# Edge ranks by six classes of tiles, with small operations moved to ScalarE

### What does this kernel compute?

```python
x = x + gnn(layernorm(x), stack([src, dst]), W1, b1, W2, b2)
x = x + ffn(layernorm(x)[None], router_w, w1, w2, w3)[0]

def conv(z, W, b):                       # twice, relu between, rows normalised after
    h = z @ W
    msg = h[src] * norm[:, None]         # norm = dis[src] * dis[dst], dis = rsqrt(degree)
    return segment_sum(msg, dst, num_segments=n) + b
```

### What does the change do?

Tile n of the window belongs to class n mod 6. Only one group of prefix products is left, over the six class sums (`class_marks`, made on VectorE in three additions); a class holds six tiles, and what earlier tiles of the same class and row hold is counted apart (`own`, `apart`, and a wider `window_sum`). `keep_prefix` runs once a block instead of six times. `codes`, `ends`, `keep_ranks`, `scale_loops` and `scale_rest` move from VectorE to ScalarE, with the register load of the window. The order of the prologue changes a little. The buffers' declarations and the prologue are left out here.

```diff
-            def prefix(b, c, first=False):
...
+            def prefix(b, first=False):
+                pe.wait_ge(classes_made, HALF * b + HALF)
+                if not first:
+                    pe.wait_ge(prefix_kept, b)
+                nc.tensor.matmul(psPrefix.rearrange("p (c t) s -> p c t s", t=2), less_upper[:],
+                                 class_marks[:, 0, :, 0:NB].rearrange("p c s t -> p c t s"), start=True, stop=True, skip_group_check=True)
+                for c in reversed(range(CLASSES - 1)):
+                    nc.tensor.matmul(psPrefix[:, c + 1:], less_ones[:],
+                                     class_marks[:, 0, c // 2, 0:NB, c % 2].unsqueeze(1).to_broadcast([P, CLASSES - 1 - c, NB]),
+                                     start=False, stop=True, skip_group_check=True)
+                nc.tensor.matmul(psPrefix, ones_b[0:1, :], cap_row[:, 0:NB].unsqueeze(1).to_broadcast([1, CLASSES, NB]),
+                                 start=False, stop=True, skip_group_check=True).then_inc(prefix_made, 1)
...
# rounds (TensorE)
-                    if bucket and q in (2, 3):
-                        prefix(d + 2, 2 * q - 2)
+                    if bucket and q == 3:
+                        prefix(d + 2)
...
-                    if bucket and q < 4:
-                        prefix(d + 2, (0, 1, 3, 5)[q])
...
# ScalarE
+            def window_of(b):
+                act.load(window_regs, window_i[0:1, bass.ds(b, 1)])
+                return bass.ds(act.snap(window_regs[0], min_val=0, max_val=TILES - WIN), WIN)
+            def codes_of(b, first=False):
+                if not first:
                     gate(act, hits_made, b)
+                window = window_of(b)
+                nc.scalar.activation(window_codes, code[:, window], ACT.Identity, bias=base_code[:, bass.ds(b, 1)]).then_inc(codes_made, 1)
+                nc.scalar.copy(window_ends, ends1[:, :, window]).then_inc(ends_now, 1)
+            def old_ranks(b):
+                nc.scalar.copy(ranks_before[:], rank1[:, window_of(b)]).then_inc(ends_now, 1)
+            def keep_ranks(b, last=False):
+                gate(act, ranks_now, b + 1)
+                nc.scalar.copy(rank1[:, window_of(b)], window_ranks).then_inc(ranks_kept, 1)
+                if not last:
+                    gate(act, ranks_kept, b + 1)
+                    old_ranks(b + 1)
...
# block_cells (ScalarE)
                 for q in range(BATCHES):
+                    if bucket and q == BATCHES - 1:
+                        codes_of(d + 3)
...
+                    if q == 1 and slots_of_next:
+                        keep_ranks(d + 1, last=not bucket)
...
-                    if bucket and q < 4:
-                        for c in ((0,), (1,), (2, 3), (4, 5))[q]:
-                            keep_prefix(d + 2, c)
+                    if bucket and q == 3:
+                        keep_prefix(d + 2)
...
# VectorE
+            def own(b):
+                v.tensor_scalar(own_codes[:], window_codes, 0.5, NB + 0.5, ALU.max, ALU.min).then_inc(marks_made, 1)
+            def classes(b):
+                gate(dve, marks_made, 2 * b + 1)
+                by_turn = marks_buf.rearrange("p (m c) s t -> p m c s t", m=TURNS)
+                v.tensor_tensor(class_marks, by_turn[:, 0:HALF], by_turn[:, HALF:], ALU.add).then_inc(classes_made, 1)
+            def classes_on(b, m):
+                gate(dve, classes_made, HALF * b + m)
+                v.tensor_tensor(class_marks[:, 0], class_marks[:, 0], class_marks[:, m], ALU.add).then_inc(classes_made, 1)
+            def apart(b):
+                gate(dve, marks_made, 2 * b + 2)
+                pad = code_pad[:]
+                earlier = bass.AP(pad.tensor, pad.offset, [pad.ap[0], [2, WIN // 2], [CLASSES, BACK], [1, 2]])
+                here = own_codes[:].rearrange("p (g t) -> p g t", t=2).unsqueeze(2).to_broadcast([P, WIN // 2, BACK, 2])
+                v.tensor_tensor(hits[:, :, 0:BACK], here, earlier, ALU.not_equal)
...
# window_sum: the sums run over BACK more columns (5 + 25 instead of 25)
...
# block_hots (VectorE)
                 if bucket:
-                    pairs(d + 2)
+                    classes(d + 2)
+                    apart(d + 2)
+                    classes_on(d + 2, 1)
                 cell_hots(d, dr, 2, 0)
+                if bucket:
+                    classes_on(d + 2, 2)
                 cell_hots(d, dr, 2, 1)
...
                     hit(d + 2)
-                    codes(d + 3, coming)
                     halve(d + 2)
                     window_sum(d + 2)
                     marks(d + 3)
+                    own(d + 3)
                 if not last:
                     cell_hots(d + 1, 1 - dr, 1, 0)
                 if bucket:
-                    rank(d + 2, window)
-                    keep_ranks(d + 2, window)
+                    rank(d + 2)
```

More of the change, by code:

```diff
@@ L77 @@
 WIN = 36
-CHUNK = 6
-CHUNKS = WIN // CHUNK
+CLASSES = 6
+TURNS = WIN // CLASSES
+HALF = TURNS // 2
+BACK = TURNS - 1
+CG = CLASSES // 2
 THIRD = WIN // 3
-assert CHUNKS * CHUNK == WIN and CHUNK % 2 == 0 and THIRD % 2 == 0 and (CHUNK + 2) * NB <= 512
+assert CLASSES * TURNS == WIN and CLASSES % 2 == 0 and TURNS % 2 == 0 and THIRD % 2 == 0 and CLASSES * NB <= 512
 NE = 8
@@ L186, in build @@
         assert SLOTS * JT * D + 3 * more_cols <= 4 * hot_cols + 3 * third_cols
-        hits = graph_buf(WIN * SC // 2, BF16).rearrange("p (g s t) -> p g s t", g=WIN // 2, t=2)
+        hits = graph_buf(WIN * (SC + BACK) // 2, BF16).rearrange("p (g s t) -> p g s t", g=WIN // 2, t=2)
         window_sums = graph_buf(WIN).rearrange("p (g t) -> p g t", t=2)
-        window_codes = graph_buf(WIN // 2, BF16)
         window_ranks = graph_buf(WIN // 2, BF16)
@@ L230, in build @@
         marks_buf = fixed_buf(WIN * SC // 2, BF16).rearrange("p (g s t) -> p g s t", g=WIN // 2, t=2)
-        pair_marks = fixed_buf(WIN // 2 * SC // 2, BF16).rearrange("p (g s) -> p g s", g=WIN // 2)
+        class_marks = fixed_buf(WIN // 2 * SC // 2, BF16).rearrange("p (m c s t) -> p m c s t", m=HALF, c=CG, t=2)
         lo_i = count_buf(TILES, I32)
@@ L259, in build @@
         iota_i = sb("iota_i", [P, P], I32)
+        code_pad = sb("code_pad", [P, BACK * CLASSES + WIN], BF16)
+        window_codes = code_pad[:, BACK * CLASSES:]
+        own_codes = sb("own_codes", [P, WIN], BF16)
+        ranks_before = sb("ranks_before", [P, WIN], BF16)
         part = sb("part", [P, 1])
@@ L280, in build @@
         xg = tiles2[:, 4 * D + 2 * ROW:4 * D + 4 * ROW].rearrange("p (r d) -> p r d", r=2)
-        near_cols = CHUNKS * (CHUNK + 2) * SC // 2
-        near = tiles2[:, 0:near_cols].bitcast(BF16).rearrange("p (c g s t) -> p c g s t", c=CHUNKS, g=CHUNK // 2 + 1, t=2)
+        near_cols = CLASSES * SC // 2
+        near = tiles2[:, 0:near_cols].bitcast(BF16).rearrange("p (c s t) -> p c s t", c=CG, t=2)
         assert near_cols <= 1200
@@ L356, in build @@
         psStart = ps[0:1, 7, 0:NBLK]
-        psPrefix = ps[:, 4, 0:(CHUNK + 2) * NB].rearrange("p (j s) -> p j s", s=NB)
+        psPrefix = ps[:, 4, 0:CLASSES * NB].rearrange("p (j s) -> p j s", s=NB)
         psSlot = ps[:, 5, 0:2 * SC].rearrange("p (q s) -> p q s", q=2)
@@ L393, in build @@
         rest_scaled = sem("rest_scaled")
+        windows_made = sem("windows_made")
         rest_made = sem("rest_made")
@@ L422, in build @@
         shifts_made = sem("shifts_made")
-        pairs_made = sem("pairs_made")
+        classes_made = sem("classes_made")
         prefix_made = sem("prefix_made")
@@ L826, in _, with keep_prefix @@
             root(2, dis_hl[0:HI, 0:LO], count_row[0:HI, :])
-            def keep_prefix(b, c, first=False):
-                gate(act, prefix_made, CHUNKS * b + (c + 1))
-                if c == 0 and not first:
-                    gate(act, hits_made, b)
-                nc.scalar.activation(near[:, c, :, 0:NB].rearrange("p g s t -> p g t s"), psPrefix.rearrange("p (g t) s -> p g t s", t=2),
+            window_regs = [act.alloc_register("act_window")]
+            def window_of(b):
[3 more added lines that the diff above has]
+                if not first:
+                    gate(act, hits_made, b)
+                window = window_of(b)
[9 more added lines that the diff above has]
+                    old_ranks(b + 1)
+            def keep_prefix(b, first=False):
+                gate(act, prefix_made, b + 1)
+                if not first:
+                    gate(act, hits_made, b)
+                nc.scalar.activation(near[:, :, 0:NB].rearrange("p c s t -> p c t s"), psPrefix.rearrange("p (c t) s -> p c t s", t=2),
                                      ACT.Relu).then_inc(prefix_kept, 1)
@@ L841, in keep_slots @@
                 nc.scalar.copy(slots[:, par], psSlot)
-                nc.scalar.copy(loops[:, bass.ds(b, 1)], psSlot[:, 0, NB:SC]).then_inc(slots_kept, 1)
+                one = bass.ds(b, 1)
+                nc.scalar.copy(loops[:, one], psSlot[:, 0, NB:SC]).then_inc(slots_kept, 1)
```

(110 more changed lines are left out.)

### What does the profiler show before the change?

One profiled execution on the slowest core, in us unless ns is written; L12 is line 12 of the kernel. 1 busy time (PEld: TensorE's weight loads), 2 busy tenths in 40 slices (PEclk: granted clock), 3 DMA queues, 4 the chain that ended last, 5 costly groups with the idle time before them and its releaser, 6 DMA issues.

```text
span 2824.7 us, 68295 instructions
## 1 busy us (share of the span) xinstructions
PE 2635.0 (93%) x21969; PEld 2150.3 (76%) x21970; DVE 1645.1 (58%) x3489; ACT 954.7 (34%) x1869; POOL 263.6 (9%) x210
## 2 busy tenths in 40 slices
PE   2884999999999999999999999994999999999998
PEld 2882788777877778777889888883777777777776
DVE  8997788888888788876233333342333333333333
ACT  1554555555555555554011111111222222222221
POOL 0000000000000000000001221032111111111111
PEclk9996999999999999999999999997999999999999
DMA  3000222222222222222677777773221212211211
GB/s 124 0 0 10 77 79 83 80 77 77 82 80 78 78 81 82 79 77 88 201 200 229 229 229 216 213 221 109 34 32 30 34 31 32 34 31 31 34 32 23
DMA packets 188128, 251.17 MB, mean 89 GB/s; under 512 B 25236, under 2 KB 184195, under 8 KB 187575
## 3 DMA queue, kind: packets, MB, share of 16 engines
q1 hardware_dynamic: 160096, 216.84, 24.4%
q0 software_dynamic: 20352, 26.26, 5.4%
q10 hardware_dynamic: 7596, 6.94, 0.7%
HBM read 131.14 MB, written 119.46 MB: 89 GB/s over the span
## 4 chain that ended last, share of the span: by engine, by line
PE 67%; DVE 18%; issue 10%; DVEq 2%; ACT 1%; DMA 1%; SPq 0%; POOLq 0%; ACTq 0%
PE ps L1149 24%; PE ps L1333 17%; PE ps L1350 10%; DVE late L1624 5%; PE ps L1119 3%; PE ps L1342 2%; DVE hid L1576 2%; PE ps L1131 2%; DVE late L1582 2%; DVE late L1611 2%; PE ps L1166 2%; PE ps L1109 1%; DVE w L1493 1%; PE ps L1103 1%; DVE late L1588 1%
## 5 line engine op out<-in xcount | busy, mean ns | idle before, releaser
L1149 PE MATMUL ps<-w 128*128 128x256 f16 x4802 | 581.9, 273 | 9.5 <-issue 9.5
L1149 PE MATMUL ps<-acc,w 128*128 128x256 f16 x4802 | 542.1, 273 | 5.2 <-DMA w<-cells 5.2
L1149 PEld LDWEIGHTS ps<-acc,w 128*128 128x128 f16 x4802 | 470.4, 99 | 59.2 <-issue 5.6
L1333 PE MATMUL ps<-w,tiles 128*128 x1696 | 508.1, 452 | 2.9 <-DVE hid L2033 2.3
L1149 PEld LDWEIGHTS ps<-w 128*128 128x128 f16 x4802 | 451.3, 98 | 73.6 <-issue 21.6
L1333 PEld LDWEIGHTS ps<-w,tiles 128*128 128x128 f32 x1696 | 322.2, 190 | 156.4 <-issue 5.9
L1624 DVE TENSOR_TENSOR late<-late,w 128x1792 bf16<-128x1792 bf16 (+1 forms) x392 | 377.1, 984 | 15.5 <-issue 7.2
L871 ACT CAST w<-ps 128x896 f16<-128x896 f32 x343 | 309.9, 904 | 170.8 <-PE ps L1131 164.7
L2033 DVE TENSOR_TENSOR hid<-hid,ps 128x684 f32<-128x684 f32 x106 | 91.9, 867 | 320.5 <-PE ps L1342 294.1
L833 ACT ACTIVATE tiles<-ps 128x392 bf16<-128x392 f32 x294 | 186.4, 634 | 263.7 <-PE ps L1109 263.7
L747 POOL DMA_INDIRECT expert_lists<-late,pos_i x98 | 97.9, 999 | 1826.9 <-DVE pos_i L1975 1799.1
(11 more groups left out here) (252 smaller groups left out, 3141.2 us busy)
## 6 DMA issues: line engine op xcount, KB each, us to landing
cells<-w SPq DMA_DIRECT2D x343, 224.0 KB, 1.9
w<-cells SPq DMA_DIRECT2D x343, 224.0 KB, 3.3
tiles<-expert_lists SPq DMA_DIRECT2D x106, 130.0 KB, 2.1
w<-rest_rows SPq DMA_DIRECT2D x49, 128.0 KB, 2.9
acc<-in_x SPq DMA_DIRECT2D x1, 6144.0 KB
late<-in_x SPq DMA_DIRECT2D x48, 128.0 KB, 2.4
out_rows<-late ACTq DMA_DIRECT2D x48, 128.0 KB, 3.1
w<-in_w SPq DMA_DIRECT2D x23, 237.0 KB
```

Source lines behind the costliest of these rows:

```text
L1149: mm = nc.tensor.matmul(psSum[dr], cells[q][:, c], of[:, part, q * CELLS + c], start=q == 0 and c == 0 and part == 0, stop=q == BATCHES - ...
L1333: mm = nc.tensor.matmul(ps[:, 2 * a + c, 0:HH], xT[:, r, k], w13[:, a, k, bass.ds(e * HP + c * HH, HH)], start=k == 0, stop=k == KC - 1)
```

### What were the times without the change?

| | |
|---|---|
| median of three runs | 2825.36 us (2823.18 to 2827.44) |
| the profiled execution: its time, its span | 2826.54 us, 2824.7 us |
| busy share of the span: TensorE, VectorE, ScalarE | 93%, 58%, 34% |
| stretch 600 to 800 us (first layer), busy of 200 us: TensorE, VectorE, ScalarE | 195.11, 164.62, 106.67 us |
| granted clock and DMA share in that stretch | 1.00, 0.22 |
| means on VectorE, 600 to 1200 us: `codes`, `ends`, `keep_ranks` | 234, 174, 179 ns |
| the same: `scale_rest`, `scale_loops`, `pairs`, `window_sum` | 152, 150, 932, 1091 ns |
| ScalarE, the same stretch: one `keep_prefix` | 634 ns, six a block |

### What was expected?

The first layer was taken as bound by TensorE and a loop of waits between it and VectorE; 2.35 us less a block on 47 blocks made 110 us, so 2825 - 110 = 2715 us, range 2690 to 2755.

### Did it help?

New time over old: 0.9586, so faster.

The changed kernel takes 2707.64 us (median of 4 runs, 2703.94 to 2711.51) against 2824.27 us for the kernel before beside it. The ratio is 0.9586, 95% interval 0.9567 to 0.9605: 116.6 us less. The profiled execution spans 2708.7 us, where before it spanned 2824.7 us.

What follows compares the result with a forecast made beforehand.

Steps and rivals of the forecast that it cites:

- TensorE's part: First-layer block, first slot one-hot's end to the block's end: three prefix groups of 0.75 us leave, 9.4 to 7.15 us.
- VectorE's part: Rest of the block, to the next first slot one-hot: loses 0.4 us, gains 0.35 us, 12.2 us remain.
- The block after: First-layer block after the change: 7.15 + 12.2 = 19.35 us, 2.35 us less than before.
- VectorE's new operations: Class sum, two smaller additions and a comparison in the first part: about 1.4 us; VectorE needs about 6.4 us, still waits.
- The block before: One measured first-layer block of 21.68 us, with VectorE running without a gap for 12.3 us in its part.
- TensorE's saving there becomes idle time: In the block's second part, where VectorE runs without a gap, TensorE's removed work shortens nothing; 12.2 us remain.
- A few microseconds either way: The prologue, ahead of the loop: its time changes by a few microseconds, up or down.
- the moved operations: In the second part, codes, keep_ranks and scale_rest leave VectorE's order: 0.4 us a block.
- The way to a slower kernel: ScalarE's register loads and self-waits delay its casts and the cut: over 2.5 us more a block, 2835 us; slower 0.02.

### Why was the prediction right, and where its sum was off?

**The cause.** The time fell because a block of the first layer is a loop of two parts, one paced by TensorE and one by VectorE, and three of the removed prefix groups stood in TensorE's part. With three idle groups put back there, and all else as in the changed kernel, an ordinary block took 21.45 us instead of 19.26: 2.18 us, or 100 us over 46 blocks, of the 116.6 us gained. That this kernel took 2824.84 us, just the time of before (ratio 1.0004), is partly chance: 16 of its blocks ran in part at the lower clock, some 1.65 us each, where before none did, and this about makes up for what else the change gained. Idle products of more than one group's time put where TensorE waits in VectorE's part cost nothing: 2696.29 us against 2707.64. The prediction said that TensorE's part would fall from 9.4 to 7.15 us, that VectorE's part would stay at 12.2 us, and that what TensorE saves in the latter would become idle time. In an ordinary block after, TensorE's part took 7.14 us (from the end of the first slot one-hot, 697.38, to `values` at 704.52 us) and VectorE's 12.13 us (from `values` at 685.25 us on). TensorE idled as forecast; that this would cost nothing did not hold.

**The block after.** 19.35 us was forecast, 19.26 us is what 38 of 46 blocks took. VectorE's new operations in TensorE's part fit into the wait that it had there: about 1.4 us was the estimate for them, and their rows give 0.62 + 2 x 0.31 + 0.27 = 1.51 us; VectorE still idles 0.94 us, where about 0.75 was forecast.

**The block before was mis-sized.** The prediction measured one block, 21.68 us, found VectorE without a gap in its part, and multiplied. The timeline has every second block at 22.10 us, with a pause of some 0.42 us where VectorE's loop turns; the mean of the 46 is 21.90 us. The pause went with the change, and came back when the small operations and the register loads were put back on VectorE. The loop's gain is therefore 46 x (21.90 - 19.26) = 121 us without the clock, not 110. The traces show where the pause comes from: in the kernel before, the last operation ahead of the loop's branch is the copy of the ranks (`keep_ranks`, 0.18 us), which waits for `rank`; the branch (L1757) comes behind it, at 690.3 us, and the loop goes on at 690.6 us, by when the copy is done. In the changed kernel the branch (L1772, 674.1 to 674.4 us) falls under a multiplication of 1.09 us that began at 673.61 us. So the turn isn't gone but hidden. This is read from the traces; no run moved the copy alone.

**The step that failed: idle time as free.** "TensorE's saving there becomes idle time" was taken at a cost of nothing. Before, TensorE waited once, 0.29 or 0.75 us a block, and the granted clock was 1.00 in all 46 blocks; after, it waited 1.01 and 0.68 us, and behind these two waits the granted clock fell in seven blocks of 46 (0.57 in 717 to 721 us), each 1.65 us longer: 11.5 us. With the waits filled by idle products no block was long and the kernel took 11.35 us less. The Trainium skill, in "TensorE: Matmul & The Clock Gate", section "A second HAM failure mode: psum-queue depth-cycling", tells of a kernel in which short idle stretches between groups of matmuls let the clock swing between its two levels at the price of throughput. There the products cycle through the banks of PSUM, here TensorE waits for VectorE; the trace agrees in so far as waits of 1.01 and 0.68 us stood ahead of fourteen products that took 3.17 us instead of 1.69.

**The prologue.** "A few microseconds either way" was 10.5 us less ahead of the loop's first block. The `memset` of the buffer for the counts fell from 2.06 to 0.31 us, which is most of 1.9 us up to the first `values`. From there to the second `values` it was 30.1 us before and 24.1 after: VectorE had waited five times, 5.8 us in all, for ScalarE, which took six prefix groups out between its casts, and now waits once, 0.66 us. The last 2.6 us lie behind that and were not followed up. The stages behind the loop took 3.8 us more; 1.1 us of it had come up by the last product of the second layer, the rest came in the experts. Its cause stays open.

**The sum.** 109.3 us in the loop (121 less 11.5), 10.5 in the prologue, 3.8 lost behind: 116 us by the spans, where 110 was forecast. The loop's figure is as near as it is by luck: two errors, the pause that was overlooked and the clock that was not reckoned with, cancel.

**The small operations.** The prediction gave the moved operations 0.4 us a block in VectorE's part. With them back on VectorE the kernel took 2759.43 us, 52 us more. That is 0.38 us in each of 46 blocks (17.5 us), the pause of 0.42 us in every second (10 us), and the clock: 1.26 us in each of 23 blocks, 29 us instead of 11.5. These make 45 us. By the profiled executions the difference is 49.6 us, 4.2 of it outside the 46 blocks; the rest up to 52 is the spread of the runs. With TensorE's waits filled on both sides the difference is 2727.37 - 2696.29 = 31 us. So of the 52 us about two fifths is TensorE's clock.

**The way to a slower kernel** that the prediction named, ScalarE's register loads and self-waits ahead of its casts, did not come about: in the rows of waits TensorE waits in the loop for VectorE alone, and ScalarE was busy 102.31 of 200 us, less than before.

### What carries over to other kernels?

Cut a steady loop at the points where one engine releases another, and ask of each removed instruction in which engine's part it stood: work in the other's part is free as long as it fits into the wait there, and taking it out is worth nothing. An operation that waits for the one right before it is badly placed at the end of a loop's turn, where the branch comes on top. Measure the loop over many turns, not one, for the turns may alternate. When TensorE is relieved enough to wait, look at the granted clock behind the wait; idle products may be cheaper than the wait.

### What did the runs show of the hardware?

- The clock can fall behind short waits, and not in every turn. Waits of 1.01 and 0.68 us: 7 of 46 blocks; the same waits in a block of 21.45 us: 16 of 46. Waits of 1.72 and 0.74 us: every time; of 1.31 and 0.74 us in the blocks between those: never. With the idle products in place, waits of 1.10 and 0.29 us: never once the loop was steady. So the length of the wait does not settle it alone. What decides in which block it falls stays open.
- Products added where TensorE would wait made the kernel faster, by 11.35 us in one kernel and 32.06 us in another.
- The turn of VectorE's loop of two blocks cost 0.42 us where the last operation was a copy of 0.18 us that waited for the one before it, and nothing to be seen where the branch fell under an operation of 1.09 us. From the branch to the next instruction of its sequencer it was 0.3 us in both. The loads of the window's register stand elsewhere in the block, ahead of `values`.
